# The opening stage of a graph and attention kernel with two buffers, and its graph blocks blended by VectorE

**Profiler page.** The page is one execution under the profiler, slowest core; times in us unless marked ns, Lnnn a source line. Parts: engine busy times, 40 slices in busy tenths (PEclk is TensorE's granted clock), DMA queues, the critical chain, the costliest instruction groups (busy, mean ns, idle before and its releaser), DMA issues.

```text
span 1055.7 us, 19037 instructions
## 1 busy us (share of the span) xinstructions
PE 856.5 (81%) x6268; PEld 526.8 (50%) x6268; DVE 734.0 (70%) x1469; ACT 540.8 (51%) x836; POOL 385.4 (37%) x422
## 2 busy tenths in 40 slices
PE   3546998999998583788979889999999995399991
PEld 2335887887877462333423433334343221288880
DVE  4566999999999792755647777777766221377773
ACT  1325887887887232145535434454455664266650
POOL 4360112112121365025432562544423434157672
PEclk9866999999999896898989999999999997599996
DMA  8100363453543014999930000100000000112215
GB/s 338 51 0 1 139 245 138 176 215 130 218 173 131 0 45 102 215 152 149 149 79 1 1 1 11 36 16 1 15 17 0 21 1 11 50 53 76 75 60 195
DMA packets 54504, 92.01 MB, mean 87 GB/s; under 512 B 4218, under 2 KB 46078, under 8 KB 50576
## 3 DMA queue, kind: packets, MB, share of 16 engines
q1 hardware_dynamic: 50640, 83.99, 30.0%
q0 software_dynamic: 3776, 6.88, 1.9%
HBM read 63.67 MB, written 24.27 MB: 83 GB/s over the span
## 4 chain that ended last, share of the span: by engine, by line
PE 54%; DVE 16%; issue 15%; POOL 8%; DMA 3%; ACT 3%; POOLq 0%; DVEq 0%; SPq 0%; ACTq 0%
PE ps L1436 12%; PE ps L1579 7%; PE ps L1415 7%; PE ps L1320 6%; PE ps L1383 5%; PE ps L1333 4%; DVE cm L1008 4%; DVE U L922 3%; PE ps L1591 3%; PE ps L1298 2%; PE ps L1335 2%; DMA half_bytes<-in_w 2%; POOL tmp L517 1%; POOL adj_bytes L548 1%; POOL U L540 1%
## 5 line engine op out<-in xcount | busy, mean ns | idle before, releaser
L1008 DVE TENSOR_REDUCE cm<-ps 128x2 f32<-128x512 f32 (+1 forms) x364 | 224.6, 667 | 113.9 <-PE ps L1383 112.7
L752 ACT ACTIVATE tmp<-ps 128x1024 f32<-128x1024 f32 (+1 forms) x182 | 180.1, 992 | 225.8 <-PE ps L1415 178.0
L1436 PE MATMUL ps<-tmp,V 128*64 128x512 f32 (+1 forms) x728 | 198.5, 624 | 17.7 <-ACT tmp L752 13.6
L1333 PE MATMUL ps<-Qs,U 128*128 128x257 f16 x676 | 131.7, 275 | 17.6 <-DVE U L922 17.4
L1320 PE MATMUL ps<-half_bytes 128*128 128x256 f16 x1014 | 140.5, 276 | 1.4 <-DVE half_bytes L906 1.4
L922 DVE TENSOR_TENSOR U<-tmp,U 128x512 f16<-128x512 f32 x169 | 133.0, 787 | 0.0
L915 DVE SCALAR_TENSOR_TENSOR tmp<-adj_bytes,tmp 128x512 f32<-128x512 int32 x169 | 122.2, 723 | 4.3 <-ACT tmp L688 2.9
L1335 PE MATMUL ps<-Qs,U 128*128 128x129 f16 x676 | 122.4, 221 | 0.0
L1383 PE MATMUL ps<-Ks,Qs 128*128 128x256 f16 (+1 forms) x728 | 112.2, 276 | 7.9 <-DVE cm L1008 7.7
L688 ACT ACTIVATE tmp<-ps 128x512 f32<-128x512 f32 x169 | 100.7, 596 | 33.0 <-PE ps L1320 33.0
L1415 PE MATMUL ps<-Qs,Ks 128*128 128x512 f16 (+1 forms) x364 | 114.9, 389 | 1.2 <-DVEq L1030 1.2
(11 more groups left out here) (163 smaller groups left out, 1182.5 us busy)
## 6 DMA issues: line engine op xcount, KB each, us to landing
adj_bytes<-in_adj SPq DMA_DIRECT2D x26, 1664.0 KB, 10.1
slot_rows<-blank SPq DMA_DIRECT2D x6, 2405.0 KB, 42.7
half_bytes<-in_w SPq DMA_DIRECT2D x3, 1536.0 KB, 9.7
Qs<-slot_rows SPq DMA_DIRECT2D x33, 130.0 KB, 2.2
adj_bytes<-in_rope SPq DMA_DIRECT2D x1, 3328.0 KB, 10.8
Qs<-half_bytes SPq DMA_DIRECT2D x12, 144.0 KB, 2.7
slot_outs<-Qs POOLq DMA_INDIRECT x66, 2.6
X<-in_x SPq DMA_DIRECT2D x2, 448.0 KB, 4.6
```

Source lines behind the costliest of these rows:

```text
L752: act.activation(dst, pair, ACT.Exp, scale=SCALE).then_inc(e_ready, 1)
L1008: dve.tensor_reduce(cm[:, t, 2 * g:2 * g + 2, j:j + 1].rearrange("p h j -> p (h j)"), row_bank(a_seen)[:, 0:2 * keys].rearrange("p (h k) - ...
L1333: pe.matmul(bank[:, 0:HW16], Gh[m % GRING][:, at:at + P], H16[:, 2 * j + w, :], start=(j == 0 and w == 0), stop=False, skip_group_check=True)
L1436: ins = pe.matmul(dst, V[:, 2 * j + u, g, :], src, start=k == 0, stop=k == slots(i) - 1, skip_group_check=True)
```

**Old kernel.**

- time, median of 3: 1054.78 us (1052.43 to 1055.07)
- profiled execution: 1057.5 us, span 1055.7 us
- mean granted PE clock: 0.918 of full speed
- busy PE, DVE, ACT, POOL: 856.5, 734.0, 540.8, 385.4 us
- chain that ended last: PE 54%, DVE 16%, issue 15%, POOL 8%, DMA 3%, ACT 3%

**Computes.**

```python
def graph(features, adj, Wq, Wk):
    Qn = cos_normalize(features @ Wq.T)
    Kn = cos_normalize(features @ Wk.T)
    att = softmax(where(adj > 0, Kn @ Qn.T, NEG), axis=1)
    prop = att @ features
    has = (sum(adj, axis=1) > 0)[:, None]
    prop = has * prop + (1 - has) * features
    return 0.5 * prop + 0.5 * features
x = x + graph(layernorm(x), adj, Wq, Wk)
x = x + attention_and_experts(layernorm(x))
```

**Patch.** The turned rows, the projections, their squares, unit rows and roots get two buffers each. The opening stage is written out block by block, without a loop over registers, and in another order on each engine. x comes in smaller parts at first, and each part has its moments and roots by itself. DVE normalizes straight into H1; POOL splits H1 and adds it to X1 there. The first rows of Ks are written by DMA instead of POOL. At the end of a graph block DVE alone adds the own rows times a share and both halves of the result, in six operations of 128 columns; ACT and POOL have no part in it. A row without neighbours is found by clamping its sum.

```diff
@@ -166,14 +168,13 @@
         nb_ = sb("nb", [P, 2, C], F32)
         tb = sb("tb", [P, BT], F32)
         tmp = sb("tmp", [P, 4096], F32)
-        sq, qn = tmp[:, 0:512], tmp[:, 512:1024]
+        sq = [tmp[:, 512 * k:512 * k + 512] for k in range(2)]
+        qn = [tmp[:, 1024 + 512 * k:1536 + 512 * k] for k in range(2)]
+        h_turned = [tmp[:, 2048 + BT * k:2048 + BT * k + BT] for k in range(2)]
         ra, rb, qr = tmp[:, 0:512], tmp[:, 512:1024], tmp[:, 1024:1536]
         Eg = [tmp[:, 1024 + 512 * k:1536 + 512 * k] for k in range(2)]
         Em = [tmp[:, 2048 + 512 * k:2560 + 512 * k] for k in range(3)]
         g_halves = U[:, :, :].rearrange("p t c -> p (t c)").bitcast(F16)
-        u_flat = U[:, :, :].rearrange("p t c -> p (t c)")
-        g_scaled = u_flat[:, 2048:2560].rearrange("p (t a c) -> p t a c", t=2, a=2)
-        g_own = u_flat[:, 2560:2816].rearrange("p (t c) -> p t c", t=2)
         Gh = [g_halves[:, 1024 * k:1024 * k + 512] for k in range(GRING)]
         Gl = [g_halves[:, 1024 * k + 512:1024 * k + 1024] for k in range(GRING)]
         H16 = Qs[:, :, :, :].rearrange("p b h t -> p (b h t)")[:, 0:NT * HW16].rearrange("p (t c) -> p t c", t=NT)
...
@@ -255,9 +258,10 @@
         hid_done, silu_done, gated, gated_high, gated_low, y_done, y_scaled = map(sem, (
             "hid_done", "silu_done", "gated", "gated_high", "gated_low", "y_done", "y_scaled"))
 
+        XR = 4
         STACKS = 3 * NH + 3 * NKV
         STACKED = [(0, 4), (4, NB)]
-        X_PARTS = [(0, 6), (6, 13), (13, 20), (20, NT)]
+        X_PARTS = [(0, 4), (4, 10), (10, 18), (18, NT)]
         GROUPS = [(0, 6), (6, 9), (9, 11), (11, 12), (12, NB)]
         FINAL = [(0, 7), (7, 14), (14, 20), (20, NT)]
         block = ctx.enter_context(nc.Block())
...
@@ -360,9 +364,18 @@
         def rows(v, n):
             return v.unsqueeze(2).to_broadcast([P, v.shape[1], n])
 
+        def part_of(i):
+
+            return next(k for k, (t0, t1) in enumerate(X_PARTS) if t0 <= 2 * i < t1 or t1 == NT)
+
+        def turned_rows(i):
+            return ps[:, i % 2, 0:BT]
+
         def nat(i):
-
-            return ps[:, bass.ds(1 + i % 2, 1), :].rearrange("p a c -> p (a c)")
+            return ps[:, 2 + i % 2, :]
+
+        def unit_turned(i):
+            return ps[:, 4 + i % 2, :]
 
         def qk_banks(i, k):
 
...
@@ -399,6 +417,13 @@
                     sp.dma_start(adj2[:, slot, k * hj:(k + 1) * hj, :],
                                  adj[i, :, k * hj:(k + 1) * hj, :]).then_inc(adj_in[k], 16)
             load_adj(0, 0)
+            sp.wait_ge(blank_ready, 1)
+            sp.dma_start(Ks[NH:32, :, :].rearrange("p g t -> p (g t)").rearrange("p (n c) -> p n c", c=2 * C),
+                         blank[NH:32, 0:2 * C].unsqueeze(1).to_broadcast([32 - NH, NKV * TP // (2 * C), 2 * C])
+                         ).then_inc(first_rows, 16)
+            sp.wait_ge(tab16_in, 32)
+            sp.dma_start(Ks[0:NH, :, :].rearrange("p g t -> p (g t)").rearrange("p (n c) -> p n c", c=C),
+                         ones16[0:NH, :].unsqueeze(1).to_broadcast([NH, NKV * TP // C, C])).then_inc(first_rows, 16)
             for k in range(2):
                 sp.wait_ge(adj_in[k], 16)
             load_adj(1, 1)
...
@@ -472,44 +497,20 @@
             pool.memset(V[:, :, :, HD + 1:VM], 0.0).then_inc(filled, 1)
             pool.memset(V[:, :, :, HD:HD + 1], 1.0).then_inc(filled, 1)
 
-            def keep_h(i):
-
+            def split_h(i):
                 pool.wait_ge(norm_ready, i + 1)
-                pool.tensor_tensor(H1[:, bass.ts(i, 2), :], nb_[:, :, :],
-                                   ones.unsqueeze(1).to_broadcast([P, 2, C]), ALU.mult).then_inc(h_kept, 1)
-
-            def split_h(i):
-                pool.wait_ge(h_kept, i + 1)
-                pool.tensor_copy(H16[:, bass.ts(i, 2), 0:C], H1[:, bass.ts(i, 2), :]).then_inc(h_high, 1)
+                pool.tensor_copy(H16[:, 2 * i:2 * i + 2, 0:C], H1[:, 2 * i:2 * i + 2, :]).then_inc(h_high, 1)
                 pool.wait_ge(h_high, 2 * i + 1)
-                pool.tensor_tensor(H16[:, bass.ts(i, 2), C + 1:HW16], H1[:, bass.ts(i, 2), :],
-                                   H16[:, bass.ts(i, 2), 0:C], ALU.subtract).then_inc(h_high, 1)
+                pool.tensor_tensor(H16[:, 2 * i:2 * i + 2, C + 1:HW16], H1[:, 2 * i:2 * i + 2, :],
+                                   H16[:, 2 * i:2 * i + 2, 0:C], ALU.subtract).then_inc(h_high, 1)
+                pool.tensor_tensor(X1[:, 2 * i:2 * i + 2, :], X1[:, 2 * i:2 * i + 2, :], H1[:, 2 * i:2 * i + 2, :],
+                                   ALU.add).then_inc(x_kept, 1)
             pool.memset(blank[:, 0:2 * C], 0.0).then_inc(blank_ready, 1)
             pool.memset(blank[:, 2 * C:2 * C + 2].bitcast(I32), NOWHERE).then_inc(blank_ready, 1)
             pool.memset(blank[:, 2 * C + 2:ROW], 0.0).then_inc(blank_ready, 1)
-            pool.wait_ge(tab_in, 48)
             for i in range(NB):
-                keep_h(i)
                 split_h(i)
 
-            pool.memset(Ks[0:32, :, :], 0.0).then_inc(pool_step, 1)
-            pool.wait_ge(pool_step, 1)
-            pool.memset(Ks[0:NH, :, :], 1.0).then_inc(filled, 1)
-
-
-            def blend(i):
-                pool.wait_ge(shares_ready, i + 1)
-                pool.tensor_tensor(g_own, H1[:, 2 * i:2 * i + 2, :],
-                                   gs[:, 4:6].unsqueeze(2).to_broadcast([P, 2, C]), ALU.mult).then_inc(blend_step, 1)
-                pool.wait_ge(g_read, 2 * (i + 1))
-                for half in range(2):
-                    pool.wait_ge(blend_step, 3 * i + 1 + half)
-                    pool.tensor_tensor(g_own, g_own, g_scaled[:, :, half, :], ALU.add).then_inc(blend_step, 1)
-                pool.wait_ge(blend_step, 3 * i + 3)
-                pool.tensor_tensor(X1[:, 2 * i:2 * i + 2, :], X1[:, 2 * i:2 * i + 2, :], g_own,
-                                   ALU.add).then_inc(x1_done, 2)
-            for i in range(NB):
-                blend(i)
 
             def rope_add(i):
                 pool.wait_ge(rope_parts, i + 1)
...
@@ -657,29 +658,41 @@
                                bias=bias[:, eps:eps + 1]).then_inc(rt_done, 1)
 
             act.wait_ge(filled, 5)
-            roots(1, 0)
-
 
             def turned_copy(i):
                 act.wait_ge(turned, i + 1)
-                wait(act, qk_done, i)
-                act.activation(tb[:, :], ps[:, 0, 0:BT], ACT.Copy).then_inc(turned_read, 1)
+                wait(act, qk_done, i - 1)
+                act.activation(h_turned[i % 2], turned_rows(i), ACT.Copy).then_inc(turned_read, 1)
 
             def qk_square(i):
                 act.wait_ge(qk_done, i + 1)
-                wait(act, sums_done, i)
-                act.activation(sq, nat(i), ACT.Square).then_inc(qk_squared, 1)
+                wait(act, sums_done, i - 1)
+                act.activation(sq[i % 2], nat(i), ACT.Square).then_inc(qk_squared, 1)
 
             def qk_root(i):
                 act.wait_ge(sums_done, i + 1)
-                wait(act, qn_done, i)
-                act.activation(ss4[:, 1, :], ss4[:, 0, :], ACT.Sqrt).then_inc(roots_done, 1)
+                wait(act, qn_done, i - 1)
+                act.activation(ss4[:, i % 2, 1, :], ss4[:, i % 2, 0, :], ACT.Sqrt).then_inc(roots_done, 1)
 
             def qk_high(i):
                 act.wait_ge(qn_turned, i + 1)
-                act.activation(QKh[:, :, bass.ts(i, BT)], ps[:, 3, :].rearrange("p (a t) -> p a t", a=2),
+                act.activation(QKh[:, :, i * BT:(i + 1) * BT], unit_turned(i).rearrange("p (a t) -> p a t", a=2),
                                ACT.Copy).then_inc(qkh_done, 1)
-            skewed(act, NB, [(4, qk_high), (3, qk_root), (0, turned_copy), (1, qk_square)])
+            for k, (t0, t1) in enumerate(X_PARTS[0:2]):
+                roots(k + 1, 0, t0, t1)
+            turned_copy(0)
+            for i in range(NB + 2):
+                if 1 <= i <= NB:
+                    qk_root(i - 1)
+                if i >= 2:
+                    qk_high(i - 2)
+                if i < NB:
+                    qk_square(i)
+                if i + 1 < NB:
+                    turned_copy(i + 1)
+                for k in range(2, len(X_PARTS)):
+                    if part_of(i + 4) == k and part_of(i + 3) < k:
+                        roots(k + 1, 0, *X_PARTS[k])
 
 
             def g_exps(m):
...
@@ -700,25 +713,14 @@
                 act.activation(unused[:, tables_loaded:tables_loaded + 1], bias[:, 0:1], func).then_inc(table_in, 1)
                 tables_loaded += 1
             load_table(ACT.Exp)
-            def result_scaled(i):
-                act.wait_ge(shares_ready, i + 1)
-                wait(act, x1_done, 2 * i)
-                for t in range(2):
-                    halves = ps[:, 4 + i % 2 * 2 + t, 0:2 * (C + 1)].rearrange("p (a c) -> p a c", a=2)[:, :, 0:C]
-                    act.activation(g_scaled[:, t, :, :], halves, ACT.Copy,
```

(192 more changed lines are left out.)

**After the run.** Faster: a run takes 4.2% less time than it did.

The changed kernel takes 1009.14 us (median of 4, 1008.60 to 1013.56) against 1054.47 us (median of 4 too, 1052.43 to 1055.07): a ratio of 0.9583, 95% interval 0.9553 to 0.9613, or 45.3 us less. The profiled execution has 1008.6 us and a span of 1005.9 us.

A forecast was written before the change was run, and what follows sets the result against it. It took single buffers to hold back the opening, with neither engine the limit, and DVE to limit graph block ends; 18 (opening) + 14 (graph stage) + 2 (tail) = 34 us off 1054.78 gave 1021 us, range 1010 to 1034.

The forecast's parts named there:

- slow because every tile has one buffer, and two buffers let DVE run through: Opening stage: with one buffer per tile neither DVE nor PE is the limit; two buffers give 3.8 us a block.
- The operation of 5.22 us: Opening stage: one DVE operation stands for 5.22 us inside the loop; about 5 us taken out of DVE's busy time.
- The size of the opening: Opening stage: blocks 49 us, moments 8, filling and draining 5; it ends near 74 us, 18 us less.
- The first normalization: Start of the opening: begins near 10 instead of 14.57 us, as it waits for four tiles of x only.
- The graph stage: Graph blocks: DVE limits block ends; 18.0 us a block, 1.2 less in each of 12 blocks, 14 us.
- POOL's hold on DVE: Graph block ends: POOL's blend makes DVE operations take 1.21 instead of 0.68 us, some 2 us a block, which goes.
- A blend operation: Graph block ends: six small DVE operations are added, 0.2 us each by estimate.
- the shorter shares: Graph block ends: work on the shares takes about 0.3 us less.
- The tail: After the last graph block: POOL's final add and ACT's scaling go, some 2 us.
- The strongest case for a slower kernel: Blend operations cost 0.7 us each, graph blocks 20 us in all; serial opening gives back 4: 1071 us; slower 0.04.

**Why the prediction was right and where it was wrong.**

**The main cause: the opening stage lost its serial chain and a hold-up by POOL, and the graph stage the hold-up of DVE by POOL.** The opening ends 28.5 us earlier (92.19 to 63.68), the graph stage is 15.6 us shorter, and the steps behind it 2.4. The old order of the steps put back into the changed kernel cost 12.6 us of the opening and 14.7 of the kernel; POOL's fills had held DVE for 5.6; POOL kept busy again at the ends of the graph blocks cost 23.2. The change took 45.3 us off. The prediction said faster, by 34 us, to 1021 with a range of 1010 to 1034: the way was right, the gain was 11 us too small, and 1009.14 lies just under the range. For the opening the way was partly luck: the change also moved the steps, for which the prediction had no term, and it was this and not the buffers that broke the chain.

**The opening, slow because every tile has one buffer, and two buffers let DVE run through: this step failed.** The projections had two banks before already. The changed kernel with single buffers again in the opening, but its new order, took 0.9578 of before, like the change itself (0.9583), with 3.3 to 3.5 us a block. With two buffers but the old order of steps it took 0.9722, 14.7 us more, and 3.9 to 4.9 us a block. The order is what counts. One round of the chain before:

```profile
42.66 0.70 DVE tmp L899
...
43.57 2.06 PE ps L1298 x4
45.63 0.87 PE ps L1307 x4
...
47.12 0.21 ACT ss L676
...
48.04 0.70 DVE tmp L899
```

Before, a normalization of unit rows (L899) was followed on the chain by the projection two blocks ahead (L1298), which had waited for the same bank; PE turned the unit rows (L1307) behind it, ACT took the high half and then the root (L676) for the next normalization. In the new order PE turns a block's unit rows in the round of their normalization, with a projection already done ahead, and ACT takes the root first. DVE then is the limit, 46.55 us busy of 56.12, and from one low half to the next it is 3.51 us in the changed kernel's chain, 3.27 in the round behind:

```profile
43.01 0.68 DVE half_bytes L914
...
46.52 0.68 DVE half_bytes L914
```

To move PE's turn alone in the old kernel made it 2.1% slower (1.0209), as the turn then met the one bank that DVE had not yet read, and a round grew to 7.47 us.

**The operation of 5.22 us: taken out of the sum rightly, but as a stall inside the loop, its cause not named.** POOL's fill of Ks held it, 5.63 us long. With the fill put off until the opening was done, the kernel before took 0.9936, the operation 0.17 us, and the opening ended 9.3 us earlier, 5.6 of them by this fill and the one behind it. The change writes these rows by DMA. The Trainium skill, "SBUF — State Buffer", section "Who interferes with whom", has it that DVE and GpSimd share one pair of SBUF ports as an exclusive lock, that a tensor_scalar can be in the mode that takes the pair, and that a DVE operation with two SBUF inputs contends with a GpSimd operation that reads SBUF, not with one that only writes it. The traces agree: the tensor_scalar waited for the fill and ended with it, while masks and low halves of the graph stage, with two SBUF inputs, kept 0.68 to 0.69 us beside the same fills; beside POOL's blend in the kernel before both rose to 1.21 at most.

**The size of the opening: 18 us said, 28.5 measured.** 3.8 us a block was said, 3.3 to 3.5 came, except where moments stand between. Its terms also add to 72 us and not to the 74 that it took (10, 49, 8 and 5). The first normalization was said to start near 10 instead of 14.57 us; 14.57 was the second block's, the first started at 12.97 and now starts at 7.56, and the first projection at 12.80 instead of 16.27. Of the 28.5 us the order accounts for 12.6 by the run with the old order, the fills for 5.6 by the run with them put off, and the earlier first projection for 3.5; about 7 are left, and no run shows whose they are. Added buffers in the old order could have a share, as they were not run alone. Part may be the loop over registers, which the change took away and no run tested by itself: with projections of 2.05 us a round took 4.91 us ahead of the loop (22.69 to 27.60) and 5.38 inside it (42.66 to 48.04), and 4.91 with the old order written out, which over the loop's seven rounds is 3 us or more by estimate. These shares come from different kernels, so their sum is a check and no more.

**The clock had no term in the sum.** TensorE's granted clock was 0.73 of full speed in the opening before and is 0.91 now; with the old order put back it was 0.72 again. These are means between the two levels, 1.2 and 2.4 GHz. PE was busy for about half of the stretch both times (40.47 us of 77.6 and 30.13 of 56.12), so that does not tell the two apart, and why the clock was lower stays open. The means are rough: at the start some rows give 1.00 where four projections took 2.05 us (33.35 in the kernel before). Later four projections took 2.04 to 2.06 us at 0.50 or 1.10 to 1.12 at 1.00, and on the serial chain that is a us a block: by estimate 4.7 of the 12.6 us that the old order cost, for five such groups. Behind DVE it no longer counts.

**The graph stage held, with two terms mis-sized.** A block was said to take 18.0 us and takes 17.86; 14 us were said and 15.6 measured. With four additions of POOL per block put back, into columns that nobody reads, a block took 19.8 us and the kernel 23.2 us more: POOL's hold on DVE is the main cause. In the kernel before, masks and low halves took 0.723 and 0.787 us in the mean and now take 0.682 and 0.681, which over 13 pairs is 1.9 us a block, as the prediction had read it. A blend operation was put at 0.2 us and takes 0.27 (0.53 for two), so the six cost 1.6 instead of 1.2; the shorter shares were put at 0.3 and give 0.6 (0.85 us of DVE a block before, 0.24 now), and the two misses nearly cancel.

**The tail, 2 us said, 2.4 measured.** POOL's final add and ACT's scaling are gone from it.

**The strongest case for a slower kernel did not come.** It wanted 0.7 us for each blend operation and an opening that stays serial.

**What to carry to other kernels.**

Before buffers are added to a chain that goes from engine to engine, write down one period of the chain from the trace, with each wait, and ask which step stands in a queue ahead of the one that the chain needs; the steps on all engines are then moved together, since one moved alone can lengthen the chain. An idle looking engine is not free: POOL's additions beside a busy DVE cost DVE time (48 of them 23.2 us), and a few small operations on DVE itself, or a DMA for a fill, were cheaper here. An odd single long operation is compared with what every other engine does in that time before it is called a stall of its own.

**What the runs showed of the hardware that was not expected.**

- A DVE operation on 4 elements a partition stood for 5.21 us behind a POOL fill of 5.63 us, and took 0.17 without it.
- The fill of 4 partitions takes 5.63 us, as long as that of 32.
- Beside POOL's additions a low half on DVE, of two SBUF inputs, takes 1.10 to 1.21 instead of 0.68 us, and a POOL addition 1.06 in the median instead of the 0.72 of the opening stage: both lose. Some of DVE's operations there keep their 0.68, as the mask at 112.64 with the additions put back.
